# A mask on VectorE moved to the end of its step, and work of stage one dealt out anew between ScalarE, GpSimd and VectorE

## The diff under test

1. In stage two VectorE masks unit k - 3 at the end of step k, behind its rmask, where before it masked unit k - 4 behind mcol of step k. So the same unit's mask runs one place earlier in the sequence. The mask of unit 12 of the last block, which stood behind the loop, is now in it.
2. In stage one the residue copies go from ScalarE to GpSimd.
3. The low parts of hidden parts 2 and 3 go from GpSimd to VectorE, behind normalize and ahead of the value copies. hlo_ready becomes two counters, one for each engine.
4. The memset of qbd stands ahead of GpSimd's two first inverse deviations.
5. ScalarE waits for GpSimd's copies of two bodies before ahead of writing q_nat again.

```diff
@@ -260,7 +260,7 @@
         nat_hi_ready, nat_lo_ready = sem("nat_hi_ready"), sem("nat_lo_ready")
         qhi_ready, khi_ready, qlo_ready, klo_ready = sem("qhi_ready"), sem("khi_ready"), sem("qlo_ready"), sem("klo_ready")
         v_copied, h_ready, hid_used, f_ready, y_ready = sem("v_copied"), sem("h_ready"), sem("hid_used"), sem("f_ready"), sem("y_ready")
-        hhi_ready, hlo_ready, xhi_ready, xlo_ready = sem("hhi_ready"), sem("hlo_ready"), sem("xhi_ready"), sem("xlo_ready")
+        hhi_ready, hlo_ready, xhi_ready, xlo_ready = sem("hhi_ready"), (sem("hlo_ready0"), sem("hlo_ready1")), sem("xhi_ready"), sem("xlo_ready")
         bias_ready = sem("bias_ready")
         nat_out = v["nat_out"]
         q_out, kst_in, y_out = v["q_out"], v["kst_in"], v["y_out"]
@@ -373,21 +373,13 @@
                 act.wait_ge(h_ready, c * FT + f + 1)
-                wait(act, hlo_ready, c * FT + f - 1)
+                wait(act, hlo_ready[1 - f // 2], FT // 2 * (c + f // 2 - 1) + f % 2 + 1)
                 nc.scalar.activation(hf[:, f % 2, :], ps_s[:, 0, f % 2, :], ACT.Relu, bias=bcol[:, 2 + f:3 + f])
                 wait(act, hid_used, (c - 1) * FT + f + 1)
                 nc.scalar.activation(hid[:, 0, f, :], ps_s[:, 0, f % 2, :], ACT.Relu,
                                      bias=bcol[:, 2 + f:3 + f]).then_inc(hhi_ready, 1)
-            def residues(part, s, i, p):
-                own = part.rearrange("p (n j x q y) -> p n j x q y", n=NQB, j=J, x=B // 2, y=2)[:, :, :, 2 * i + p, :, :]
-                for b in range(2):
-                    ins = nc.scalar.activation(own[:, :, :, :, b], q_nat[:, i % 2, s, :, 2 * p + b, :].rearrange("p n (q j) -> p n j q", j=J),
-                                               ACT.Copy)
-                return ins
             copy_xT(0, 0)
             act.wait_ge(w_in, 144)
@@ -399,16 +391,14 @@
                     if p == 0 and i >= 2:
                         act.wait_ge(nat_out[i % 2], 32)
+                        act.wait_ge(qhi_ready, 2 * i - 2)
+                        act.wait_ge(qlo_ready, 2 * i - 2)
                     nc.scalar.activation(q_nat[:, i % 2, 0, :, 2 * p:2 * p + 2, :], natural(ps_o[:, :]),
                                          ACT.Identity, bias=bcol[:, 0:1]).then_inc(nat_hi_ready, 1)
-                    act.wait_ge(nat_hi_ready, c + 1)
-                    residues(q_hi, 0, i, p).then_inc(qhi_ready, 1)
                     if not (last and p == 1):
                         copy_xT(c + 1, 1 - p)
                     hidden(c, 0)
                     hidden(c, 1)
-                    act.wait_ge(nat_lo_ready, c + 1)
-                    residues(q_lo, 1, i, p).then_inc(qlo_ready, 1)
                     act.wait_ge(k_ready, c + 1)
                     nc.scalar.activation(k_hi[:, tiles(i, p, CH * P)], ps_r[:, :], ACT.Identity,
                                          bias=bcol[:, 1:2]).then_inc(khi_ready, 1)
@@ -430,21 +420,32 @@
                 pool.wait_ge(var_ready, c + 1)
                 nc.gpsimd.tensor_tensor(rstd[:, p, :], vare[:, p, :], neghalf[:, :], ALU.pow).then_inc(rstd_ready, 1)
+            def residues(part, s, i, p):
+                pool.wait_ge((nat_hi_ready, nat_lo_ready)[s], 2 * i + p + 1)
+                own = part.rearrange("p (n j x q y) -> p n j x q y", n=NQB, j=J, x=B // 2, y=2)[:, :, :, 2 * i + p, :, :]
+                for b in range(2):
+                    ins = nc.gpsimd.tensor_copy(own[:, :, :, :, b],
+                                                q_nat[:, i % 2, s, :, 2 * p + b, :].rearrange("p n (q j) -> p n j q", j=J))
+                return ins
             def hidden_low(c, f):
                 pool.wait_ge(hhi_ready, c * FT + f + 1)
-                nc.gpsimd.tensor_tensor(hid[:, 1, f, :], hf[:, f % 2, :], hid[:, 0, f, :], ALU.subtract).then_inc(hlo_ready, 1)
+                nc.gpsimd.tensor_tensor(hid[:, 1, f, :], hf[:, f % 2, :], hid[:, 0, f, :], ALU.subtract).then_inc(hlo_ready[0], 1)
+            nc.gpsimd.memset(v["qbd"][:, :, :, :, :].rearrange("p s g h c -> p (s g h c)").bitcast(F32), 0.0).then_inc(zero_q, 1)
             inverse_deviation(0, 0)
             inverse_deviation(1, 1)
-            nc.gpsimd.memset(v["qbd"][:, :, :, :, :].rearrange("p s g h c -> p (s g h c)").bitcast(F32), 0.0).then_inc(zero_q, 1)
             def body(i, last):
                 for p in range(2):
                     if not last:
                         inverse_deviation(2 * i + p + 2, p)
-                    for f in range(FT):
-                        hidden_low(2 * i + p, f)
+                    residues(q_hi, 0, i, p).then_inc(qhi_ready, 1)
+                    hidden_low(2 * i + p, 0)
+                    residues(q_lo, 1, i, p).then_inc(qlo_ready, 1)
+                    hidden_low(2 * i + p, 1)
                     if isinstance(i, int) and i + p == 0:
                         nc.gpsimd.memset(v["qrel"][:, :, :, :].rearrange("p h j c -> p (h j c)").bitcast(F32), 0.0).then_inc(zero_q, 1)
             loop(pool, body)
@@ -550,6 +551,10 @@
                         in1=k_hi[:, tiles(i, p, CH * P)], op0=ALU.add, op1=ALU.subtract).then_inc(klo_ready, 1)
                     if not last:
                         normalize(i + 1, p, c + 2)
+                    for f in range(FT // 2, FT):
+                        dve.wait_ge(hhi_ready, c * FT + f + 1)
+                        nc.vector.tensor_tensor(hid[:, 1, f, :], hf[:, f % 2, :], hid[:, 0, f, :],
+                                                ALU.subtract).then_inc(hlo_ready[1], 1)
                     dve.wait_ge(v_ready, c + 1)
                     v4 = ps_y[:, :].rearrange("p (t g e) -> p t g e", t=CH, g=G)
                     v_hi = v_sb[:, tiles(i, p), :, 0:VD]
@@ -628,7 +633,7 @@
                 wait(pe, y_ready, c)
                 for f in range(FT):
-                    pe.wait_ge(hlo_ready, c * FT + f + 1)
+                    pe.wait_ge(hlo_ready[f // 2], FT // 2 * c + f % 2 + 1)
                     for t in range(CH):
                         for x in range(2):
                             ins = nc.tensor.matmul(ps_f[:, P * t:P * t + P], hid[:, x, f, P * t:P * t + P],
@@ -1178,8 +1183,6 @@
                     wait(dve, shifted, n - 1)
                     nc.vector.tensor_reduce(mcol[:, k % 2, :], ps_tb, X_AXIS, ALU.max).then_inc(mcol_ready, 1)
-                    if unit(qb, k - 4):
-                        mask_outputs(*unit(qb, k - 4))
                     if unit(qb, k - 5):
                         low_outputs(*unit(qb, k - 5))
                     rel = relative_of(qb, k)
@@ -1200,6 +1203,8 @@
                     rel = relative_of(qb, k - 1) if k else None
                     if rel:
                         divide_relative(*rel)
+                    if unit(qb, k - 3):
+                        mask_outputs(*unit(qb, k - 3))
             dve.wait_ge(qrel_in, 16 * NDMA)
             for x in range(4):
                 if x % 2 == 0:
@@ -1238,7 +1243,6 @@
                     nc.vector.tensor_tensor(y_v[:, qh, b0:b0 + 4, :], (ps_t, ps_o)[half][:, :].rearrange("p (b n) -> p b n", b=4),
                                             y_v[:, qh, b0:b0 + 4, :], ALU.add).then_inc(y_sum_ready, 1)
-            mask_outputs(NQB - 1, UNITS - 4)
             low_outputs(NQB - 1, UNITS - 5)
             low_outputs(NQB - 1, UNITS - 4)
             outputs(UNITS - 3)
```

## What the kernel has to compute

```
xn = layernorm(x)
q, k, v = proj(xn)                         # 16 heads of 8
scores = (q.k + q.rel_k[clip(j - i)]) / sqrt(8)
w = softmax(scores)
att = w.v + sum_j w * rel_v[clip(j - i)]   # then @ Wo.T + bo
ffn = relu(xn @ quant(W1).T + b1) @ quant(W2).T + b2
out = x + att + ffn
```

## Where the time went without the edit

| | |
|---|---|
| runs | 611.48, 612.66, 612.52 us; median 612.52 |
| profiled execution | 610.89 us, span 609.1 us |
| TensorE busy, matmul / weight load | 533.7 us (88%) / 489.7 us (80%) |
| VectorE | 508.8 us (84%) |
| ScalarE | 466.0 us (77%) |
| GpSimd | 149.5 us (25%) |
| mean granted TensorE clock | 0.962 |
| DMA | 26.34 MB, 43 GB/s on average |
| stage two starts | at 108.9 us of the span |

### One profiled run, no edit

The page is one execution under the profiler, slowest core; times in us unless marked ns, Lnnn a source line. Parts: engine busy times, 40 slices in busy tenths (PEclk is TensorE's granted clock), DMA queues, the critical chain, the costliest instruction groups (busy, mean ns, idle before and its releaser), DMA issues.

```text
span 609.1 us, 25643 instructions
## 1 busy us (share of the span) xinstructions
PE 533.7 (88%) x10578; PEld 489.7 (80%) x10578; DVE 508.8 (84%) x1353; ACT 466.0 (77%) x993; POOL 149.5 (25%) x170
## 2 busy tenths in 40 slices
PE   0777796689999999999999999999999999999996
PEld 0354464578989898898989898999898989898896
DVE  6798967699888989888888888888888888989734
ACT  1686885589887978898889788878887898879511
POOL 4345554032222213131313131313122222210000
PEclk9997999799999999999999999989999999999778
DMA  8312565911000010101010101010100001000243
GB/s 184 125 45 77 129 111 133 161 27 29 12 20 15 17 23 8 27 7 28 4 29 4 30 3 30 2 30 5 26 11 22 13 19 18 15 3 4 64 116 104
DMA packets 75835, 26.34 MB, mean 43 GB/s; under 512 B 55008, under 2 KB 72904, under 8 KB 75592
## 3 DMA queue, kind: packets, MB, share of 16 engines
q1 hardware_dynamic: 74832, 24.19, 17.9%
q10 hardware_dynamic: 888, 0.53, 0.3%
HBM read 13.16 MB, written 8.40 MB: 35 GB/s over the span
## 4 chain that ended last, share of the span: by engine, by line
PE 51%; DVE 15%; issue 14%; ACT 1%; DVEq 0%; ACTq 0%
PE ps_r L878 11%; PE ps_r L880 10%; PE ps_s L950 8%; PE ps_o L848 6%; DVE obd L1143 5%; PE ps_t L938 5%; PE ps_o L852 4%; PE ps_o L850 4%; DVE mcol L1180 3%; DVE big L1113 2%; DVE mx L1109 2%; PE ps_s L902 1%; PE ps_y L862 1%; PE ps_t L927 1%; PE ps_o L927 1%
## 5 line engine op out<-in xcount | busy, mean ns | idle before, releaser
L756 POOL COPY by_q_room<-qrel 96x256 uint32<-96x256 uint32 x120 | 98.3, 821 | 340.8 <-PE ps_t L938 293.9
L1113 DVE TENSOR_TENSOR big<-p,big 128x512 f16<-128x512 f32 x256 | 172.1, 673 | 0.1
L1027 ACT ACTIVATE big<-p 128x512 f16<-128x512 f32 x256 | 161.5, 632 | 6.1 <-PE ps_r L880 6.1
L878 PE MATMUL ps_r<-gwin,big 128*128 128x17 f16 x1024 | 133.3, 207 | 0.0
L880 PE MATMUL ps_r<-gwin,big 128*128 128x9 f16 x1024 | 132.6, 203 | 0.0
L1180 DVE TENSOR_REDUCE mcol<-ps_t 128x4 bf16<-128x512 bf16 x128 | 88.2, 689 | 53.0 <-PE ps_t L938 53.0
L880 PEld LDWEIGHTS ps_r<-gwin,big 128*128 128x128 f16 x1024 | 128.2, 164 | 0.0
L878 PEld LDWEIGHTS ps_r<-gwin,big 128*128 128x128 f16 x1024 | 125.9, 162 | 0.0
L1007 ACT ACTIVATE p<-ps_s 128x512 f32<-128x512 f32 x128 | 77.8, 607 | 46.0 <-PE ps_s L950 44.0
L848 PE MATMUL ps_o<-v_sb,big 128*128 128x33 f16 x1024 | 90.6, 178 | 21.5 <-DVE obd L1143 7.8
L848 PEld LDWEIGHTS ps_o<-v_sb,big 128*128 128x128 f16 x1024 | 80.9, 96 | 33.0 <-issue 31.7
(11 more groups left out here) (110 smaller groups left out, 873.7 us busy)
## 6 DMA issues: line engine op xcount, KB each, us to landing
kst<-big SPq DMA_DIRECT2D x48, 64.0 KB, 2.0
qrel<-qr_dram SPq DMA_DIRECT2D x192, 16.0 KB
qbd<-q_dram SPq DMA_DIRECT2D x192, 16.0 KB
q_dram<-by_q_room SPq DMA_DIRECT2D x8, 256.0 KB, 3.1
y_dram<-big SPq DMA_DIRECT2D x4, 512.0 KB, 4.4
qr_dram<-big SPq DMA_DIRECT2D x4, 512.0 KB, 8.3
big<-y_dram SPq DMA_DIRECT2D x4, 512.0 KB, 6.9
out<-big SPq DMA_DIRECT2D x4, 512.0 KB, 3.2
```

The lines of the kernel that those rows point to most:

```text
L878: nc.tensor.matmul(r_ps[:, q % QH, :], hi, win, start=(q % QH == 0 and kh == 0), stop=False, skip_group_check=True)
L1027: nc.scalar.activation(probs[:, k // 8, 0, kh, k % 8, :], p32[:, k % 2, kh, :], ACT.Copy).then_inc((hi0_ready, hi_ready)[kh], 1)
L1113: nc.vector.tensor_tensor(probs[:, k // 8, 1, kh, k % 8, :], p32[:, k % 2, kh, :], probs[:, k // 8, 0, kh, k % 8, :], ALU.subtract).then_i ...
```

## Measured

The edit saved 4.1% of the run time.

The changed kernel takes 587.22 us as the median of 4 runs (586.09 to 588.13), the kernel before 612.12 in the same comparison; the ratio is 0.9593, 95% interval [0.9572, 0.9613]. I had said 593, range 584 to 606. The profiled execution took 588.13 us against 610.89.

What follows compares the result with a forecast made beforehand. In stage two TensorE and VectorE were both near full, neither alone the limit, with TensorE waiting for the mask. Profiled 610.9 + 7.9 (stage one) - 27 (stage two) = 591.8; median 1.6 higher, so 593 us, range 584 to 606.

Steps and rivals of the forecast that it cites:

- The wait for rmask: Stage two, VectorE: the moved mask waits for rmask's end and signal, 0.09 to 0.2 us a step, taken as 0.13.
- rival 2: Stage two: VectorE becomes the limit, a group of eight steps takes 28 us, gain 14, total 606; chance 0.12.
- less 2.6 for the thin margin: Stage two: 2.6 us taken off the gain, since eight steps at 26.9 us leave only 0.3 above VectorE's 26.6.
- VectorE's 25.55 us of eight steps: Stage two: VectorE's busy time before the change, to which 8 x 0.13 was added to give 26.6 us.
- my bound of 31.7: Stage two: upper bound of the gain, all of TensorE's 31.7 us wait ahead of the value products (L848).
- R: Stage one: time of one GpSimd residue copy, taken as 0.61 us; each 0.1 changes the stage by 2.6 us.
- VectorE's spare time: End of stage one: VectorE had 1.8 us to spare before the DMA queue's end, taken off the stage's cost.
- The loop: Stage one: VectorE, GpSimd and ScalarE wait on each other in a ring, so a chunk takes 11.6 us against 9.81.
- the head: Start of stage one: the earlier qbd memset gains 2.0 us, chunk 0 loses 1.3, so chunk 1 starts 0.7 sooner.
- rival 1: Stage one: copies are quick, about 0.41 us each, so the stage costs 2.7 and the total is 588; chance 0.17.
- The rule against the change: Stage one: two-input VectorE instructions and GpSimd SBUF reads exclude each other; summed as nothing, or 5 us more if held.
- the three signs of being wrong: Copies beyond 1 us; stage two starting before 110; VectorE without idle time in stage two and TensorE mostly waiting for mx.

Runs made afterwards that it cites:

- the late copy: Changed kernel, with GpSimd's second copy of each stage-two step waiting for VectorE's first low part instead of ScalarE's copy of the scores: 572.72 us.
- the far step: Changed kernel, with the stage-one residue copy reading the same elements at an inner step of 256 bytes instead of 8: 592.9 us in one run.
- the low parts first: Changed kernel, with GpSimd in stage one making its two low parts before the four residue copies: 582.12 us.

## Afterwards

### Why the prediction was right, and where it was not

**The mask.** Right: the wait ahead of L848 went from 31.7 to 0.7 us, and the mask fits in the end of the step. The wait for rmask costs what I took: rmask starts at 234.11 and the mask at 234.31, 0.20 where the next instruction could have started after 0.09, so 0.11 (taken: 0.13).

**Stage two, the loss of 2.6.** I had it as a loss of 2.6 us, "where sums of relative outputs or GpSimd's copies make a VectorE step long", and as rival 2. Stage two gained 23.6, not 27, so the term "less 2.6 for the thin margin" was too small. GpSimd's copies are among the causes that I had named, but not what they did. I took VectorE's 25.55 us of eight steps as fixed. It held for one order of two instructions that exclude each other; the edit turned the order over, and four low parts became 0.44 us longer, 1.8 us in eight steps, and 25.55 + 1.8 is about the 27.32 measured. This is rival 2, VectorE as the limit, in a weaker form and for another reason. With the late copy stage two gains 500.2 - 461.8 = 38.4 us, more than my bound of 31.7. That bound had counted only the one wait, and in stage two the weight loads are also busy 9.8 us less (446.0 to 436.2).

**R.** Stage one cost 0.7 and not 7.9. By the terms of my sum, with the starts of VectorE's low query parts as measured: chunk 1 starts 2.1 us sooner (30.63 against 32.70; I said 0.7), chunks 1 to 5 take 3.4 more (56.75 against 53.36; I said 7.6), chunks 6 and 7 take 1.3 more (I said 2.8), and 1.9 of VectorE's spare time goes (I said 1.8). The step "I take R = 0.61" is the main error: R is 0.40, and 20 copies at 0.21 less are 4.2 us, the whole difference in chunks 1 to 5. The loop itself was right, 10.74 us by its terms and 10.76 measured. At the head the memset gained 2.4 instead of 2.0, and chunk 0 lost 0.4 instead of 1.3.
The value 0.40 is that of rival 1, to which I gave 0.17. Its reason, that the residue copy moves half the bytes of L756, does not hold: with the far step the same 256 two-byte elements take 0.58, nearly the 0.62 of L756 with nothing beside it.
The Trainium skill had R right: GPSIMD Engine Reference, section Performance pitfalls for Q7 kernels, gives a dearer element beyond a step of 8 bytes. Here 256 elements take 0.40 us with steps of 2 and 8 bytes and 0.58 with 256, which agrees in direction and about in ratio (0.69 against 1.9 / 2.9 = 0.66).

**The rule against the change.** Of the Trainium skill, SBUF - State Buffer, section Who interferes with whom, I used what it says only for the new low parts of stage one, where in the changed kernel it cost nothing (with the low parts first it costs about 0.4 us a chunk). Its place was stage two, where the low part (two SBUF inputs) meets GpSimd's copy (reads SBUF). The page calls this contention an exclusive lock and says that the order of issue decides who is blocked. The traces of the kernels before and after agree: 1.12 against 0.68 us for the one, 1.04 against 0.62 for the other.

**The total.** The two errors, a cost 7.2 us too high in stage one and a gain 3.4 us too high in stage two, partly offset, and that the total came within 6 us of 593 is in part luck. That the change is faster, and by the wait that I named, was right: the mask alone brings the whole gain. In stage one the loop is there as I wrote it, but a loss was forecast and none can be told: the head and VectorE's spare time give back what the loop costs. But of the three signs of being wrong that I had listed, one came and one came in part: stage two starts before 110 (at 109.63), and VectorE has next to no idle time in stage two while TensorE waits for mx, though 58 times and not in most of its 128 steps. They point at just these two errors.

What stays open: no run shows why the copies come ahead of VectorE's low part by 0.1 to 0.2 us in all four steps rather than in some. That VectorE, once held, is late again in the next step, and that this keeps the order, is argued and not shown. Open is also why, with the late copy, one meeting lengthens both instructions, the low part and the copy, to 0.90 us.

### What to carry to other kernels

Before an edit shifts one engine against another, list the pairs of instructions that exclude each other and ask who comes first now and who after: the loser may change, and with it the bound. Where a helper engine has room, let it wait for the start of a stretch in which the others do not need what it holds; here one semaphore was worth 14.5 us. When work is handed to an idle engine, put what others wait for first in its row: the order of six instructions was worth 5.1 us. And try the change without the handing over: here the copies could as well have stayed on ScalarE (582.6 us against 582.1 with the best order on GpSimd).

### What the runs showed of the hardware that I had not expected

When a low part of VectorE and a copy of GpSimd start 0.1 to 0.2 us apart, the one that starts first keeps nearly its usual time (the copy 0.66 to 0.73 us, where it takes 0.62 alone), and the other ends a nearly fixed time behind the first one's end. After the change the low part ends 0.55 to 0.56 us behind the copy in all four steps (232.92 against 232.36 in the first); before, the copy ended 0.47 to 0.48 us behind the low part (235.68 against 235.20). So 0.1 us in the order of starts decides which of the two engines pays some 0.4 us. It is not so at every distance: with the late copy a copy that starts 0.55 us ahead and its low part both last 0.90.
A GpSimd copy of 256 two-byte elements takes 0.40 us between starts, and the same time whether it reads with a step of 2 or of 8 bytes; at 256 bytes it takes 0.58.
